# Three low parts of expert weights and the one-hot product of the routing moved from VectorE to GpSimd

## The chip, the cores and the metric

The kernel runs on one core of one Trainium2 chip. The metric is the device time of one execution in microseconds (us). The engines of the core are TensorE (PE, with its weight loads as PEld), VectorE (DVE), ScalarE (ACT), GpSimd (POOL) and SyncE (SP), each with its own instruction stream; they meet at semaphores.

## The reference

The reference is one layer of a graph network on 3125 nodes of width 256: a layer norm, a sum over 50,000 weighted edges with two dense products, a linear attention branch, and a mixture of experts. Only the last part matters here:

```
logits = xf @ gate_w + gate_b            # 3125 x 8
probs = softmax(logits)
top2_vals, top2_idx = top_k(probs, 2)
cw = zeros(N, E).at[arange(N)[:, None], top2_idx].add(top2_vals)
for each expert e:                        # 8 experts, 256 -> 512 -> 256
    h = gelu(xf @ W1[e] + b1[e]);  y = h @ W2[e] + b2[e]
    out = out + cw[:, e] * y
x = x + out
```

## The kernel before

The nodes lie in 25 tiles (NT) of 128 rows. There are three stages. In the first, up to about 550 us, GpSimd gathers edge rows with indirect DMAs (L416), TensorE sums them with one-hot matmuls, and the dense and attention branches run beside that. In the second, the **routing** (about 552 to 592 us), VectorE works out on small tensors which two experts each row takes and where each row goes in a list sorted by expert. In the third, the **experts** (592 to 806 us), 56 tiles of 128 sorted rows (two at a step, 28 steps) are gathered by GpSimd (L1289), transposed, multiplied by W1 of their expert, put through gelu, multiplied by W2 and scattered back (L1295). A short combine ends the kernel.

There is no scheduler: each engine's program is written out by hand in the order in which it runs, and every hand-over is a semaphore. The routing is a chain on VectorE in which `L(...)` makes each operation wait for the one ahead of it. Most of its operations are tensor_tensor with two inputs in SBUF, of 128x200 or smaller.

**Top and low parts.** The experts' weights are used in two float32r parts. For each of seven pieces (`splits`, numbers 0 to 6, each 128x2048) ScalarE copies the top part (`take_top`, L1050), and `take_low` (L1055) subtracts it from the whole to get the low part: a tensor_tensor with two SBUF inputs. Before, GpSimd takes the low parts of pieces 0 and 1 (535.7 to 544.7 us), and VectorE takes the other five: piece 2 while ScalarE computes the exponential, pieces 3 and 4 after `chosen_ready` while TensorE ranks the rows (L1232, L1233), piece 5 ahead of the experts' step 0 and piece 6 right behind it. ScalarE takes the tops of pieces 3 to 6 one after the other from 553 us. TensorE waits for the lows of pieces 0 to 4 ahead of its first expert step and for all of them ahead of the first W2 product (i = 3).

**The one-hots.** The list is inverted by matmuls of one-hots in 10 chunks (c) of 5 tiles, with two buffers (`c % 2`). For a chunk VectorE makes `hit` (128x5x56, L1193: which tile of the list), `hot_row` (128x5x128, L1194: which row in it) and the first half of `hot_tile` as `hit` times the tile numbers (L1196); ScalarE makes its second half from `hit` (L1227). TensorE multiplies five pairs (L1240) when `hots_ready` and `hots_ready_b` say so, and its `hots_used` gives a buffer back to VectorE two chunks later. Behind the last chunk VectorE makes `from_row` and `to_row` (L1204 to L1215), and GpSimd's gathers of step 0 wait for `rows_ready` 3.

Of the kernel before, what the change touches and what calls it, by code (L numbers as in the profile page):

```python
# [7 lines left out]
F32R = mybir.dt.float32r  # L8
# [31 lines left out]
def graph_layer(nc, a, out):  # L40
# [979 lines left out]
    for n in ("var_ready", "std_ready", "inv_ready", "shift_ready", "n2_ready", "n2_T", "n2T_ready",  # L1020
              "logit_ready", "logit_kept", "soft", "chosen_ready", "ranks_ready", "pool_consts", "hots_ready", "inverse",
              "rows_ready",
              "top_taken", "low_by_pool", "low_by_dve", "hots_used", "hits", "hots_ready_b", "xg_split", "he_split", "xg_split_top", "he_split_top", "xg_T", "xgT_ready", "he_ready", "hs_ready", "heT_ready", "gelu_ready", "ye_ready", "y_ready"):
        S[n] = sem(n)


# [9 lines left out]
    part_w1 = lambda k, s: (e_w1[:, k, s], top_w1[k][:, s], low_w1[k][:, s])  # L1036
    part_w2 = lambda c: (e_w2[:, c, :], top_w2[c], low_w2[c])
    splits = [part_w2(0), part_w1(*W1_PIECES[1]), part_w1(*W1_PIECES[0]), part_w1(*W1_PIECES[2]), part_w1(*W1_PIECES[3]), part_w2(1), part_w2(2)]
    POOL_LOWS = 2
    w1_loaded = [sem(f"w1_loaded{n}") for n in range(4)]  # L1040
    w2_loaded = [sem(f"w2_loaded{c}") for c in range(HC)]
    b1_loaded, b2_loaded = sem("b1_loaded"), sem("b2_loaded")
# [9 lines left out]
    def take_low(eng, n):  # L1052
        whole, top, low = splits[n]
        eng.wait_ge(S["top_taken"], n + 1)
        eng.tensor_tensor(low.bitcast(F32R), whole, top, ALU.subtract).then_inc(S["low_by_pool" if n < POOL_LOWS else "low_by_dve"], 1)  # L1055

    xg_loaded = [sem(f"xg_loaded{b}") for b in range(2)]
    y_stored = [sem(f"y_stored{b}") for b in range(2)]
# [42 lines left out]
    def pool_norm(pool):  # L1101
        def ramp(out, pattern, start, by_partition):
            pool.iota(out, pattern=pattern, base=start, channel_multiplier=by_partition, allow_small_or_imprecise_dtypes=True).then_inc(S["pool_consts"], 1)


        ramp(rev[:, :], [[-1, NE]], NE, 0)
        ramp(jt[:, :], [[1, TT]], 0, 0)

        ramp(tile_nr[:, :, :], [[NT, 2], [1, NT]], 1, 0)
        ramp(in_tile[:, :], [[0, 1]], 0, 1)  # L1110

        ramp(no_row[:, :], [[P, TT]], 2 * NP + 1, 1)
        pool.wait_ge(S["row_done"], NT)
        for n in range(POOL_LOWS):
            take_low(pool, n)


    per_e = lambda v, n=NT: v.unsqueeze(2).to_broadcast([P, n, NE])
# [11 lines left out]
    def dve_router(dve):  # L1130
# [3 lines left out]
        dve.wait_ge(S["pool_consts"], 5)  # L1134
        L(red(rmax[:, :], logits[:, :, :], AX.X, ALU.max))
        tt(rtmp[:, :, :], logits[:, :, :], per_e(rmax[:, :]), ALU.subtract).then_inc(S["soft"], 1)
        take_low(dve, POOL_LOWS)
        dve.wait_ge(S["soft"], 2)
        L(red(rmax[:, :], probs[:, :, :], AX.X, ALU.add))
        L(dve.reciprocal(rmax[:, :], rmax[:, :]))  # L1140
# [9 lines left out]
                L(dve.scalar_tensor_tensor(out=probs[:, :, :], in0=picks[:, 0, :, :], scalar=-2.0, in1=probs[:, :, :], op0=ALU.mult, op1=ALU.add))  # L1150
        L(tt(chosen[:, :, :], picks[:, 0, :, :], picks[:, 1, :, :], ALU.add))
        tt(chosen[:, :, :], chosen[:, :, :], per_e(valid[:, :]), ALU.mult).then_inc(S["chosen_ready"], 1)
        for n in range(POOL_LOWS + 1, POOL_LOWS + 3):
            take_low(dve, n)

        dve.wait_ge(S["ranks_ready"], 1)
        L(dve.tensor_copy(run_in[:, :, :].rearrange("p e t -> p t e"), by_e(bank[1][:, 0:TN])))
# [28 lines left out]
        for c in range(2 * CHUNKS):  # L1186
            cut_, b = slice(c * NB, (c + 1) * NB), c % 2
            at = lambda v, n: v.rearrange("p k t -> p (k t)")[:, cut_].unsqueeze(2).to_broadcast([P, NB, n])
            along = lambda lo, n: iota_w[:, lo:lo + n].unsqueeze(1).to_broadcast([P, NB, n])

            if c >= 2:
                dve.wait_ge(S["hots_used"], c - 1)
            tt(hit[:, b], at(place[:, 1], TT), along(1, TT), ALU.is_equal).then_inc(S["hits"], 1)  # L1193
            tt(hot_row[:, b].bitcast(F32R), at(place[:, 0], P), along(0, P), ALU.is_equal)  # L1194
            dve.wait_ge(S["hits"], c + 1)
            tt(hot_tile[:, b, :, 0:TT].bitcast(F32R), hit[:, b], at(tile_nr[:, :, :], TT), ALU.mult).then_inc(S["hots_ready"], 1)  # L1196

        L(tt(past[:, :, :], jt[:, :].unsqueeze(2).to_broadcast([P, TT, NE - 1]), until[:, 0:NE - 1].unsqueeze(1).to_broadcast([P, TT, NE - 1]), ALU.is_ge))
        L(red(t_exp[:, :], past[:, :, :], AX.X, ALU.add))
# [29 lines left out]
    def pe_router(pe):  # L1229
        pe.wait_ge(S["chosen_ready"], 1)  # L1230
        c = chosen[:, :, :].rearrange("p t e -> p (t e)")
        pe.matmul(bank[0][:, 0:TN], before[:, :], c, start=True, stop=True)  # L1232
        pe.matmul(bank[1][:, 0:TN], ones[:, :], c, start=True, stop=True).then_inc(S["ranks_ready"], 1)  # L1233
        for n in range(2 * NT):

            if n % NB == 0:
                pe.wait_ge(S["hots_ready"], n // NB + 1)
                pe.wait_ge(S["hots_ready_b"], n // NB + 1)
            b = n // NB % 2
            ins = pe.matmul(bank[2][:, 0:2 * TT], hot_row[:, b, n % NB, :].bitcast(F32R), hot_tile[:, b, n % NB, :].bitcast(F32R), start=(n == 0), stop=(n == 2 * NT - 1))  # L1240
            if n % NB == NB - 1 and n < 2 * NT - 1:
                ins.then_inc(S["hots_used"], 1)
        ins.then_inc(S["inverse"], 1)
# [65 lines left out]
    def pe_experts(pe):  # L1309
        e_of = {}  # L1310

        def step(i):
            if busy(i, 3):
                for b in range(2):
                    e = e_of[(i - 3) * 2 + b]
                    pe.wait_ge(S["he_split"], (i - 3) * 2 + b + 1)
                    if i == 3 and b == 0:
                        pe.wait_ge(w2_loaded[SPLIT], 16)
                        pe.wait_ge(S["low_by_dve"], len(splits) - POOL_LOWS)
                    if i > 3:  # L1320
                        pe.wait_ge(S["y_ready"], (i - 4) * 2 + b + 1)
                    for c in range(SPLIT):
                        rows_ = slice(c * P, (c + 1) * P)
                        split_product(pe, bank[6 + b][:, 0:D], heT_top[:, b, rows_], heT_low[:, b, rows_], top_w2[c], low_w2[c], ds(e * D, D), c == 0, False)
                    ins = pe.matmul(bank[6 + b][:, 0:D], heT[:, b, SPLIT * P:HE], e_w2[:, SPLIT, ds(e * D, D)], start=False, stop=True)  # L1325
                    ins.then_inc(S["ye_ready"], 1)
            load_experts(mybir.EngineType.PE, e_of, i)
            if busy(i, 2):
                for b in range(2):
                    pe.wait_ge(S["hs_ready"], (i - 2) * 2 + b + 1)  # L1330
                    for c in range(HC):
                        ins = pe.transpose(bank[4 + b][:, c * P:(c + 1) * P], hs[:, b, c * P:(c + 1) * P], ident[:, :])  # L1332
                    ins.then_inc(S["heT_ready"], 1)
            if busy(i, 1):
                for b in range(2):
                    e = e_of[(i - 1) * 2 + b]
                    pe.wait_ge(S["xg_split"], (i - 1) * 2 + b + 1)
                    for k in range(KH):
                        rows_ = slice(k * P, (k + 1) * P)
                        ins = split_product(pe, bank[2 + b][:, 0:HE], xgT_top[:, b, rows_], xgT_low[:, b, rows_], top_w1[k], low_w1[k], ds(e * HE, HE), k == 0, k == KH - 1)  # L1340
                    ins.then_inc(S["he_ready"], 1)
            if busy(i, 0):
                for b in range(2):
                    pe.wait_ge(xg_loaded[b], i * 16 + 16)
                    for h in range(KH):
                        ins = pe.transpose(bank[b][:, h * P:(h + 1) * P], xg[:, b, h * P:(h + 1) * P], ident[:, :])  # L1346
                    ins.then_inc(S["xg_T"], 1)

        pe.wait_ge(S["rows_ready"], 1)
        pe.wait_ge(S["low_by_pool"], POOL_LOWS)  # L1350
        pe.wait_ge(S["low_by_dve"], len(splits) - 2 - POOL_LOWS)
        for i in range(STEPS + 3):
            step(i)

# [22 lines left out]
    def dve_experts(dve):  # L1377
# [30 lines left out]

        dve.wait_ge(S["rows_ready"], 3)
        dve.wait_ge(b2_loaded, 16)  # L1410
        take_low(dve, len(splits) - 2)
        step(0)
        take_low(dve, len(splits) - 1)
        for i in range(1, STEPS + 3):
            step(i)

# [47 lines left out]
    with nc.Block() as block:  # L1464

        @block.sync
        def _(sp):
            sp_prologue(sp)
            sp_graph(sp)
            sp_norm(sp)  # L1470
            sp_combine(sp)

        @block.gpsimd
        def _(pool):
            pool_prologue(pool)
            pool_graph(pool)
            pool_far(pool)
            pool_norm(pool)
            pool_experts(pool)

        @block.scalar
        def _(act):
            act_prologue(act)
            act_graph(act)
            act_router(act)
            act_experts(act)
            act_combine(act)

        @block.vector
        def _(dve):  # L1490
            dve_prologue(dve)
            taken = dve_graph(dve)
            dve_far(dve, taken)
            dve_router(dve)
            dve_experts(dve)
            dve_combine(dve)

        @block.tensor
        def _(pe):
            pe_prologue(pe)  # L1500
            pe_graph(pe)
            pe_far(pe)
            pe_router(pe)
            pe_experts(pe)
# [23 lines left out]
```

## Time and profile before

| what | us |
|---|---|
| median of 3 runs | 848.59 (847.7 to 848.8) |
| the profiled execution, whole | 844.72 |
| its span, first to last instruction | 842.8 |
| TensorE busy in the span | 732.3 (87%) |
| VectorE busy | 542.4 (64%) |
| GpSimd busy | 504.9 (60%) |
| ScalarE busy | 250.5 (30%) |

The profiled execution lies 3.9 us under the median of the timed runs; 1.9 us of its 844.72 lie outside the span. Busy shares over the whole span say little on the routing, 40 us in which TensorE does little: that stretch is read from the timeline.

### The profile page before, as it was taken

Reading aid. Unit: us, or ns where it says so; the run is one execution under the profiler, and the core shown is the slowest. Engines: PE = TensorE matmul, PEld = TensorE weight load, DVE = VectorE, ACT = ScalarE, POOL = GpSimd, SP = SyncE. Lnnn points to the kernel's source line nnn. Section 1 sums busy time; section 2 is a strip of 40 time slices with the busy share of each in tenths; the row PEclk is TensorE's granted clock in tenths of the full one; section 3 lists DMA queues with packets and bytes.
Section 4 is the critical chain, followed back from the end, with each engine's and each line's share of the span. In section 5 each row is a group of like instructions: output and inputs, shape, how many; then the busy total and the mean of one; then the engine's idle time right before and its main releaser. Section 6 shows DMA issues by size and latency. Waiting matters only on the chain.

```text
span 842.8 us, 14633 instructions
## 1 busy us (share of the span) xinstructions
PE 732.3 (87%) x5098; PEld 678.6 (81%) x5098; DVE 542.4 (64%) x1407; ACT 250.5 (30%) x685; POOL 504.9 (60%) x533
## 2 busy tenths in 40 slices
PE   2789999889999999999999999816599999999810
PEld 2579999788999999999999999715488888888810
DVE  6746666636656667666675664289677777777627
ACT  2811111111233333333333222442244444333300
POOL 1177777777777777777777777700455555555300
PEclk9989999959999999999999999855799999999955
DMA  8574444533344343445434365630122222222158
GB/s 249 170 242 130 135 126 129 117 107 105 104 118 117 112 118 113 118 116 162 116 111 114 112 206 164 205 121 0 37 77 76 77 76 75 77 76 75 52 189 279
DMA packets 63036, 103.29 MB, mean 123 GB/s; under 512 B 15226, under 2 KB 43855, under 8 KB 62836
## 3 DMA queue, kind: packets, MB, share of 16 engines
q0 software_dynamic: 24192, 66.09, 26.9%
q1 hardware_dynamic: 35186, 32.45, 12.1%
q10 hardware_dynamic: 3586, 3.80, 1.3%
q8 instruction: 44, 0.72, 0.4%
q14 instruction: 28, 0.23, 0.1%
HBM read 85.21 MB, written 17.09 MB: 121 GB/s over the span
## 4 chain that ended last, share of the span: by engine, by line
PE 68%; POOL 12%; DVE 7%; DMA 5%; issue 5%; SPq 2%; ACT 1%; ACTq 0%; POOLq 0%; DVEq 0%
PE bank L1268 16%; PE bank L429 15%; POOL e_w L416 11%; PE bank L542 9%; PE bank L531 4%; PE bank L1325 3%; PE bank L1332 3%; PE bank L448 2%; PE bank L564 2%; PE bank L454 2%; PE bank L476 2%; PE bank L479 2%; PE bank L463 2%; SPq L1434 2%; PE bank L575 2%
## 5 line engine op out<-in xcount | busy, mean ns | idle before, releaser
L416 POOL DMA_INDIRECT e_w<-xn_rows,c_src x392 | 378.0, 964 | 152.8 <-issue 115.8
L429 PEld LDWEIGHTS bank<-spare,e_w 128*128 128x128 f32 x1568 | 193.8, 198 | 18.0 <-issue 13.3
L429 PE MATMUL bank<-spare,e_w 128*128 128x64 f32 x1568 | 193.1, 278 | 12.4 <-DMA e_w<-xn_rows,c_src 12.4
L1289 POOL DMA_INDIRECT aggT<-xn_rows,from_row x56 | 58.5, 1045 | 113.3 <-PE bank L1346 57.2
L614 DVE TENSOR_TENSOR aggT<-aggT,bank 128x128 f32 x98 | 27.7, 283 | 112.1 <-PE bank L429 71.5
L1268 PE MATMUL bank<-xT_parts,aggT_parts 128*128 x224 | 84.4, 387 | 2.3 <-DVE aggT_parts L1384 2.2
L1365 ACT ACTIVATE aggT<-bank,e_b 128x128 f32<-128x128 f32 x224 | 60.8, 383 | 85.2 <-PE bank L1332 85.2
L1295 POOL DMA_INDIRECT expert_results<-aggT,to_row x56 | 55.5, 990 | 34.3 <-DVE aggT L1395 26.1
L1268 PE MATMUL bank<-mix_w_parts,aggT_parts 128*128 x224 | 74.1, 342 | 0.0
L1382 DVE CAST aggT_parts<-aggT 128x256 fp32r<-128x256 f32 (+1 forms) x112 | 39.6, 354 | 37.7 <-ACT aggT L1365 31.9
L542 PE MATMUL bank<-xT,mix_w 128*128 128x128 f32 x400 | 61.7, 277 | 0.0
L542 PE MATMUL bank<-e_b,mix_w 128*128 128x128 f32 x400 | 61.0, 275 | 0.0
L1384 DVE TENSOR_TENSOR aggT_parts<-aggT,aggT_parts 128x256 fp32r<-128x256 f32 (+1 forms) x112 | 55.1, 492 | 3.9
L542 PEld LDWEIGHTS bank<-xT,mix_w 128*128 128x128 f32 x400 | 53.2, 192 | 0.3
L542 PEld LDWEIGHTS bank<-e_b,mix_w 128*128 128x128 f32 x400 | 52.7, 192 | 0.0
L1268 PEld LDWEIGHTS bank<-xT_parts,aggT_parts 128*128 128x128 f32 x224 | 43.0, 192 | 7.5 <-issue 2.9
L661 DVE TENSOR_SCALAR e_b<-bank 128x512 f32<-128x512 f32 x25 | 17.3, 691 | 48.2 <-PE bank L479 48.2
L1268 PE MATMUL bank<-q_w_parts,aggT_parts 128*128 x168 | 47.7, 284 | 0.0
L531 PE MATMUL bank<-mix_w,spare 128*128 128x256 f32 x200 | 47.4, 380 | 0.0
L1268 PEld LDWEIGHTS bank<-mix_w_parts,aggT_parts 128*128 128x128 f32 x224 | 42.9, 191 | 5.1
L745 DVE RECIPROCAL e_b<-e_b 128x256 f32<-128x256 f32 x25 | 43.6, 1744 | 2.9 <-ACT e_b L829 2.9
L1268 PE MATMUL bank<-e_w_parts,aggT_parts 128*128 x112 | 44.4, 397 | 0.0
(221 smaller groups left out, 1348.3 us busy)
## 6 DMA issues: line engine op xcount, KB each, us to landing
e_w<-xn_rows,c_src POOLq DMA_INDIRECT x392, 2.8
q_w<-in_L_ffn_W SPq DMA_DIRECT2D x4, 1024.0 KB, 6.1
e_w<-in_L_ffn_W SPq DMA_DIRECT2D x4, 1024.0 KB, 5.8
xn_rows<-e_w SPq DMA_DIRECT2D x5, 640.0 KB, 3.3
q_w<-xn_rows SPq DMA_DIRECT2D x25, 128.0 KB, 2.3
xn_rows<-q_w SPq DMA_DIRECT2D x25, 128.0 KB
xres<-in_x SPq DMA_DIRECT2D x4, 640.0 KB, 8.8
e_w<-expert_results SPq DMA_DIRECT2D x5, 512.0 KB, 6.7
```

Source lines behind the costliest of these rows:

```text
L416: pool.indirect_dma_start(out=ring[c % RING], out_offset=None, in_=xn_rows[:, :], in_offset=bass.IndirectOffsetOnAxis(ap=c_src[:, c:c + 1] ...
L429: ins = pe.matmul(win(g)[:, m * WIN:(m + 1) * WIN], ring[s][:, m * P:(m + 1) * P], onehot[:, g % HOTS, j, :], start=(j == 0 and m == 0), s ...
L531: ins = pe.matmul(ps_m2[:, 0:D], hT[:, k, :], w_2[:, k, :], start=(k == 0), stop=(k == H1 // P - 1))
L542: ins = pe.matmul(ps_hid[:, o * P:(o + 1) * P], w_1[:, k, o * P:(o + 1) * P], rhs, start=(k == 0), stop=(k == 2 * KH - 1))
L614: dve.tensor_tensor(v, v, win(g)[:, 0:KH * WIN].rearrange("p (h n) -> p h n", h=KH), ALU.add).then_inc(S["win_added"], 1)
L745: dve_link(dve, dve.reciprocal(den, den))
L1268: ins = pe.matmul(out, x.bitcast(F32R), w[:, columns].bitcast(F32R), start=(first and n == 0), stop=(last and n == len(parts) - 1))
L1289: pool.indirect_dma_start(out=xg[:, b, :], out_offset=None, in_=xn2_rows[:, :], in_offset=bass.IndirectOffsetOnAxis(ap=from_row[:, 2 * i + ...
L1295: pool.indirect_dma_start(out=results[:, :], out_offset=bass.IndirectOffsetOnAxis(ap=to_row[:, 2 * i + b:2 * i + b + 1], axis=0), in_=ye[: ...
L1365: ins = act.activation(heT[:, b, c * P:(c + 1) * P], bank[4 + b][:, c * P:(c + 1) * P], ACT.Gelu, bias=e_b1[:, ds(e * HC + c, 1)])
L1382: dve.tensor_copy(top.bitcast(F32R), whole).then_inc(S[done + "_top"], 1)
L1384: dve.tensor_tensor(low.bitcast(F32R), whole, top, ALU.subtract).then_inc(S[done], 1)
```

## The change

GpSimd now takes the low parts of pieces 0, 1, 4, 5 and 6, VectorE those of 2 and 3. The product L1196 goes to a new function of GpSimd, `pool_hots`, between `pool_norm` and `pool_experts`; it signals with a new semaphore `hots_ready_c`, for which TensorE waits too. `hots_ready` is now given by `hot_row`. No sizes, types or buffers change.

```diff
-    POOL_LOWS = 2
+    POOL_LOWS, DVE_LOWS = (0, 1, 4, 5, 6), (2, 3)
...
-        for n in range(POOL_LOWS):
+        for n in POOL_LOWS:
             take_low(pool, n)
+
+    def pool_hots(pool):
+        for c in range(2 * CHUNKS):
+            b = c % 2
+            numbers = tile_nr[:, :, :].rearrange("p k t -> p (k t)")[:, c * NB:(c + 1) * NB].unsqueeze(2).to_broadcast([P, NB, TT])
+            pool.wait_ge(S["hits"], c + 1)
+            pool.tensor_tensor(hot_tile[:, b, :, 0:TT].bitcast(F32R), hit[:, b], numbers, ALU.mult).then_inc(S["hots_ready_c"], 1)
...
-        take_low(dve, POOL_LOWS)
+        take_low(dve, DVE_LOWS[0])
...
-        for n in range(POOL_LOWS + 1, POOL_LOWS + 3):
-            take_low(dve, n)
+        take_low(dve, DVE_LOWS[1])
...
-            tt(hot_row[:, b].bitcast(F32R), at(place[:, 0], P), along(0, P), ALU.is_equal)
-            dve.wait_ge(S["hits"], c + 1)
-            tt(hot_tile[:, b, :, 0:TT].bitcast(F32R), hit[:, b], at(tile_nr[:, :, :], TT), ALU.mult).then_inc(S["hots_ready"], 1)
+            tt(hot_row[:, b].bitcast(F32R), at(place[:, 0], P), along(0, P), ALU.is_equal).then_inc(S["hots_ready"], 1)
...
                 pe.wait_ge(S["hots_ready_b"], n // NB + 1)
+                pe.wait_ge(S["hots_ready_c"], n // NB + 1)
...
-                        pe.wait_ge(S["low_by_dve"], len(splits) - POOL_LOWS)
+                        pe.wait_ge(S["low_by_pool"], len(POOL_LOWS))
...
-        pe.wait_ge(S["low_by_pool"], POOL_LOWS)
-        pe.wait_ge(S["low_by_dve"], len(splits) - 2 - POOL_LOWS)
+        pe.wait_ge(S["low_by_pool"], len(POOL_LOWS) - 2)
+        pe.wait_ge(S["low_by_dve"], len(DVE_LOWS))
...
-        take_low(dve, len(splits) - 2)
         step(0)
-        take_low(dve, len(splits) - 1)
         for i in range(1, STEPS + 3):
             step(i)
...
             pool_norm(pool)
+            pool_hots(pool)
             pool_experts(pool)
```

GpSimd from `pool_norm` to the experts' second gathers, before. L1055 is `take_low`; `q_w` and `e_w` hold whole pieces, `xT_parts`, `mix_w_parts` and `spare_parts` tops:

```order
L1055 TENSOR_TENSOR q_w_parts<-q_w,xT_parts 128x2048 [waits top_taken,row_done]
L1055 TENSOR_TENSOR e_w_parts<-e_w,xT_parts 128x2048 [waits top_taken]
L1289 DMA aggT<-xn_rows,from_row 128x256 [waits n2_stored2,rows_ready,n2_stored1,n2_stored0]
L1289 DMA aggT<-xn_rows,from_row 128x256
L1289 DMA aggT<-xn_rows,from_row 128x256 [waits xg_T]
```

GpSimd at the same place, after (the "x2" are pieces 1 and 4; L1122 is the product of `pool_hots`):

```order
L1055 TENSOR_TENSOR q_w_parts<-q_w,xT_parts 128x2048 [waits top_taken,row_done]
L1055 TENSOR_TENSOR e_w_parts<-e_w,xT_parts 128x2048 [waits top_taken] x2
L1055 TENSOR_TENSOR q_w_parts<-q_w,mix_w_parts 128x2048 [waits top_taken]
L1055 TENSOR_TENSOR q_w_parts<-q_w,spare_parts 128x2048 [waits top_taken]
L1122 TENSOR_TENSOR aggT_parts<-aggT,tile_nr 128x5x56 [waits hits] x10
L1294 DMA aggT<-xn_rows,from_row 128x256 [waits n2_stored2,rows_ready,n2_stored1,n2_stored0]
```

Three subtractions, each held until ScalarE has the top, and ten products, each held until VectorE has `hit`, now stand ahead of the first gathers.

VectorE in the routing, before, from the end of the choice of experts to the start of the ranks; after this come the ranks and the chunk loop:

```order
L1152 TENSOR_TENSOR aggT<-aggT,valid 128x200 [waits dve]
L1055 TENSOR_TENSOR e_w_parts<-e_w,mix_w_parts 128x2048 [waits top_taken]
L1055 TENSOR_TENSOR e_w_parts<-e_w,xT_parts 128x2048 [waits top_taken]
L1157 COPY aggT<-bank 128x25x8 [waits ranks_ready]
L1159 SCALAR_TENSOR_TENSOR aggT<-aggT 128x200 [waits dve]
```

The same place on VectorE after:

```order
L1159 TENSOR_TENSOR aggT<-aggT,valid 128x200 [waits dve]
L1055 TENSOR_TENSOR e_w_parts<-e_w,mix_w_parts 128x2048 [waits top_taken]
L1163 COPY aggT<-bank 128x25x8 [waits ranks_ready]
L1165 SCALAR_TENSOR_TENSOR aggT<-aggT 128x200 [waits dve]
```

One subtraction less stands ahead of the ranks. In the chunk loop, two rounds on VectorE before:

```order
L1193 TENSOR_TENSOR aggT<-place,iota_w 128x280 [waits hots_used]
L1194 TENSOR_TENSOR aggT_parts<-place,iota_w 128x640
L1196 TENSOR_TENSOR aggT_parts<-aggT,tile_nr 128x5x56 [waits hits]
L1193 TENSOR_TENSOR aggT<-place,iota_w 128x280 [waits hots_used]
L1194 TENSOR_TENSOR aggT_parts<-place,iota_w 128x640
L1196 TENSOR_TENSOR aggT_parts<-aggT,tile_nr 128x5x56 [waits hits]
```

And after:

```order
L1199 TENSOR_TENSOR aggT<-place,iota_w 128x280 [waits hots_used]
L1200 TENSOR_TENSOR aggT_parts<-place,iota_w 128x640
L1199 TENSOR_TENSOR aggT<-place,iota_w 128x280 [waits hots_used]
L1200 TENSOR_TENSOR aggT_parts<-place,iota_w 128x640
```

A chunk is two operations of VectorE instead of three.

## Rows read from the trace of the kernel before

**Rows 1.** Busy time by stretch (columns in the first line), three stretches.
```profile
core 0: us, PE busy (x) PEld busy (x) DVE busy (x) ACT busy (x) POOL busy (x), PEclk, DMA share, GB/s
...
552.00:573.00 21.00, 1.70 (x4) 1.17 (x4) 19.63 (x46) 7.65 (x5) 0.00 (x0) 0.50 0.28 101
573.00:592.00 19.00, 13.16 (x50) 11.41 (x50) 18.48 (x45) 5.29 (x10) 0.00 (x0) 0.50 0.00 0
...
613.00:800.00 187.00, 184.79 (x1201) 165.64 (x1199) 134.54 (x313) 75.13 (x266) 101.31 (x102) 1.00 0.24 73
```
**Rows 2.** Timeline, 554 to 566 us: start us, us, engine line op out<-in [idle before].
```profile
554.82 1.89 ACT L1050 ACTIVATE xT_parts<-e_w 128x2048 fp32r<-128x2048 f32 x1
...
556.68 0.37 DVE L1146 TENSOR_TENSOR aggT<-aggT,rev 128x200 f32<-128x200 f32 x1
...
557.48 0.37 DVE L1148 TENSOR_TENSOR aggT<-rev,rmax 128x200 f32<-128x200 f32 x1
...
558.68 0.37 DVE L1145 TENSOR_TENSOR aggT<-aggT,wts 128x200 f32<-128x200 f32 x1
...
561.93 0.87 PE L1233 MATMUL bank<-aggT,ones 128*128 128x200 f32 x2
563.16 2.28 DVE L1055 TENSOR_TENSOR e_w_parts<-e_w,xT_parts 128x2048 fp32r<-128x2048 f32 x1
565.37 0.57 DVE L1157 COPY aggT<-bank 128x200 f32<-128x200 f32 x1
```
**Rows 3.** Timeline, 572 to 588 us: the first chunk and the end of the last.
```profile
572.77 0.45 DVE L1193 TENSOR_TENSOR aggT<-place,iota_w 128x280 f32<-128x280 f32 x1
573.14 0.82 DVE L1194 TENSOR_TENSOR aggT_parts<-place,iota_w 128x640 fp32r<-128x640 f32 x1
...
573.87 0.44 DVE L1196 TENSOR_TENSOR aggT_parts<-aggT,tile_nr 128x280 fp32r<-128x280 f32 x1
574.23 0.44 DVE L1193 TENSOR_TENSOR aggT<-place,iota_w 128x280 f32<-128x280 f32 x1
574.37 1.14 PEld L1240 LDWEIGHTS bank<-aggT_parts 128*128 128x128 f32 x5 [12.10 <-DVE aggT_parts L1196]
...
587.50 0.56 DVE L1198 TENSOR_TENSOR aggT<-jt,until 128x392 f32<-128x392 f32 x1
```
**Rows 4.** Timeline, 591 to 605 us: the first gathers and what waits for them.
```profile
591.50 2.29 DVE L1055 TENSOR_TENSOR q_w_parts<-q_w,mix_w_parts 128x2048 fp32r<-128x2048 f32 x1
592.30 2.33 POOL L1289 DMA_INDIRECT aggT<-xn_rows,from_row  x1 [47.60 <-DVE from_row L1215]
...
596.42 0.69 PE L1346 MATMUL bank<-ident,aggT 128*128 128x128 f32 x2 [7.46 <-DMA aggT<-xn_rows,from_row]
...
599.49 2.28 DVE L1055 TENSOR_TENSOR q_w_parts<-q_w,spare_parts 128x2048 fp32r<-128x2048 f32 x1
599.88 2.71 POOL L1289 DMA_INDIRECT aggT<-xn_rows,from_row  x1 [0.30 <-issue]
...
604.42 0.44 PE L1346 MATMUL bank<-ident,aggT 128*128 128x128 f32 x2 [0.99 <-DMA aggT<-xn_rows,from_row]
```
**Rows 5.** GpSimd's edge gathers: xcount, duration ns min/median/max, first and last start.
```profile
L416 POOL DMA_INDIRECT e_w<-xn_rows,c_src x392: 942/946/1198, 38.0 to 534.1; - x196
```
**Rows 6.** Timeline of GpSimd, 535 to 545 us: its two subtractions.
```profile
535.71 4.52 POOL L1055 TENSOR_TENSOR q_w_parts<-q_w,xT_parts 128x2048 fp32r<-128x2048 f32 x1
540.20 4.51 POOL L1055 TENSOR_TENSOR e_w_parts<-e_w,xT_parts 128x2048 fp32r<-128x2048 f32 x1
```
**Rows 7.** Timeline, 91 us: VectorE first, GpSimd's index read second.
```profile
91.22 0.42 DVE L673 TENSOR_TENSOR xres<-xres,q_w 128x256 f32<-128x256 f32 x1
91.31 1.15 POOL L416 DMA_INDIRECT e_w<-xn_rows,c_src  x1 [0.30 <-issue]
```
**Rows 8.** Timeline, 66 us: both within 0.03 us.
```profile
65.95 0.48 DVE L601 TENSOR_TENSOR spare<-spare,c_w 128x256 f32<-128x256 f32 x1
65.98 0.95 POOL L416 DMA_INDIRECT e_w<-xn_rows,c_src  x1 [0.30 <-issue]
```
**Rows 9.** The view of group 5, of L601 of VectorE.
```profile
L601 DVE TENSOR_TENSOR spare<-spare,c_w x98: 424/425/486, 34.4 to 526.3; 128x256 f32<-128x256 f32 x98
```

More of the change, by code:

```diff
@@ L1022, in graph_layer @@
               "rows_ready",
-              "top_taken", "low_by_pool", "low_by_dve", "hots_used", "hits", "hots_ready_b", "xg_split", "he_split", "xg_split_top", "he_split_top", "xg_T", "xgT_ready", "he_ready", "hs_ready", "heT_ready", "gelu_ready", "ye_ready", "y_ready"):
+              "top_taken", "low_by_pool", "low_by_dve", "hots_used", "hits", "hots_ready_b", "hots_ready_c", "xg_split", "he_split", "xg_split_top", "he_split_top", "xg_T", "xgT_ready", "he_ready", "hs_ready", "heT_ready", "gelu_ready", "ye_ready", "y_ready"):
         S[n] = sem(n)
@@ L1054, in take_low @@
         eng.wait_ge(S["top_taken"], n + 1)
-        eng.tensor_tensor(low.bitcast(F32R), whole, top, ALU.subtract).then_inc(S["low_by_pool" if n < POOL_LOWS else "low_by_dve"], 1)
+        eng.tensor_tensor(low.bitcast(F32R), whole, top, ALU.subtract).then_inc(S["low_by_pool" if n in POOL_LOWS else "low_by_dve"], 1)
     xg_loaded = [sem(f"xg_loaded{b}") for b in range(2)]
```

## The prediction, made before the changed kernel was run

> **What bounds the kernel now.** Read the busy time by stretch first [rows 1]. From 613 to 800 us TensorE is busy for 184.79 of 187 us at full clock (1.00): no work of GpSimd or VectorE taken away there can help. From 552 to 592 us it is the other way round: VectorE is busy for 19.63 of 21 us and then for 18.48 of 19 us, GpSimd for none of it, and TensorE is granted 0.50 of its clock (its level of 1.2 GHz) after having had almost nothing to do. So the routing is a chain on VectorE, and a microsecond off that chain is a microsecond off the kernel, as is one added.
>
> The timeline shows the chain. The small operations follow each other every 0.40 us, 0.37 us of it busy [rows 2]. After the choice of experts come two subtractions; TensorE's ranks are there at 561.93 + 0.87 = 562.80 us, but the copy that takes them starts only at 565.37, behind the second subtraction, which started at 563.16 [rows 2]. Then the ranks, then ten chunks: the first `hit` starts at 572.77, the operation behind the last chunk at 587.50, so a chunk takes 14.73 / 10 = 1.47 us, 0.36 us of it L1196 (573.87 to 574.23) [rows 3]. TensorE needs 1.14 us for five weight loads of a chunk [rows 3] and waits for VectorE in each. Last come the gathers, the third part of the path: each stands beside a subtraction of VectorE [rows 4].
>
> **The change part by part.**
>
> *Piece 4 off VectorE.* The copy of the ranks can start at 563.16 instead of 565.37; the ranks, at 562.80, are no longer late. **-2.2 us.**
>
> *Pieces 5 and 6 off VectorE.* They do not cost VectorE much: it waits for the gathers anyway. But look at the gathers beside them. One takes 2.33 us and ends at 594.63, which is 0.84 us after the subtraction's end at 593.79; the other takes 2.71 us and ends at 602.59, 0.82 us after its subtraction's end at 601.77 [rows 4]. A gather's instruction alone takes 0.946 us in the median of 392 [rows 5]. So the gather was held until VectorE had finished. Without piece 5 the first gather ends 2.33 - 0.95 = 1.38 us sooner, so does the one behind it, and TensorE, which waits for the data at 596.42, starts that much sooner: **-1.4 us**. Without piece 6 TensorE's wait of 0.99 us at 604.42 goes [rows 4]; behind it TensorE is nearly full: **-1.0 us**. (The instruction is 1.76 us shorter, but only the wait can be won.)
>
> The Trainium skill ("SBUF — State Buffer", Who interferes with whom) tells of a tensor_tensor that did not stall a DMA issued by GpSimd. By that these 2.4 us would stay and the forecast would be 2.4 us higher. The rows differ, and decide.
>
> *Three subtractions on GpSimd during the chain.* This is the term that decides. One takes 4.51 us on GpSimd [rows 6]. The first can start when ScalarE has the top of piece 4, at 554.82 + 1.89 = 556.71 us [rows 2], in the middle of VectorE's choice of experts. If nothing interferes, three take until 556.71 + 3 x 4.51 = 570.2 us, just under the first `hit`, which would now come at 572.77 - 2.2 = 570.6 us. Then this part would cost nothing: that cover is 0.4 us wide.
>
> But does something interfere? Three observations. First, in both cases above GpSimd stood still while VectorE ran an operation with two SBUF inputs. Second, it holds for short ones: an edge gather issued 0.09 us after such an operation of 0.42 us takes 1.15 us instead of 0.95 [rows 5, 7] and ends 0.82 us after the operation, as above. Third, the other way: where the gather's index read falls together with the operation, that one takes 0.48 us, against a median of 0.425 us in 98 [rows 8, 9]. That read is one number per partition, so 0.06 us is all it can hold. A subtraction of 128x2048 reads 4096 numbers per partition for 4.5 us. I read this as exclusion in both directions: who reads first through the shared way keeps it until the instruction ends. No row has a long GpSimd operation beside a VectorE operation with two SBUF inputs, so this is bounded from both sides: 0 us (no hold at all) to the whole of the three subtractions, 3 x 4.51 = 13.5 us.
>
> The Trainium skill (same page and section) states that rule: such a VectorE instruction contends with a GpSimd one that reads SBUF, and whichever issues first has the ports for its whole length. By this rule, the first two observations agree to 0.02 us.
>
> With exclusion: VectorE's L1146 runs to 557.05; GpSimd's first subtraction follows, to 561.56. L1148, due at 557.48 [rows 2], waits until then and runs to 561.93. GpSimd's second one waited for it and runs to 566.44; one more operation of VectorE, to 566.81; GpSimd's third to 571.32. The reduction between is free (one input). VectorE's second L1145, at 558.68 before [rows 2], now starts at 571.32: **+12.6 us**. GpSimd's three in a row without letting VectorE in give about the same (+12 to +13).
>
> *The product on GpSimd.* By size 280/2048 x 4.51 = 0.62 us; as an upper bound twice VectorE's own 0.44 us = 0.88, since 4.51 is twice 2.28. I take 0.66, near the proportional value. VectorE issues `hot_row` right behind `hit`, so GpSimd waits for its end, then VectorE's next `hit` waits for the product: both have two SBUF inputs. A chunk is then 1.47 - 0.36 + 0.66 = 1.77 us instead of 1.47: 10 x 0.30 = **+3.0 us** (+2.6 to +5.2). ScalarE's half of `hot_tile` stays hidden, as before. TensorE's 1.14 us too.
>
> *Queues.* On GpSimd the ten products stand ahead of the gathers of step 0, but the last is needed for `from_row` anyway, so nothing is added. TensorE's new wait for `hots_ready_c` has only the chunks' matmuls behind it. Its wait for all low parts, ahead of its first W2 product, is covered: GpSimd has them by 571 us, 30 us ahead.
>
> **Sum:** -2.2 - 1.4 - 1.0 + 12.6 + 3.0 = +11.0 us. On the profiled execution's own 844.72 us that is 855.7; on the median of 848.59, on which the result will be judged, **859.6 us**.
>
> **The rivals.**
>
> *A. No exclusion of VectorE by GpSimd.* For it: no row shows a VectorE operation held for more than 0.06 us, and the edge stage has hundreds of gathers beside such operations. Against it: a gather's read is tiny. Then the subtractions end at 570.2 and are hidden, a chunk is set by TensorE's 1.14 us with its hand-over, about 1.2 us: 10 x (1.47 - 1.2) = -2.7. Sum: -2.2 - 1.4 - 1.0 - 2.7 = -7.3, **841.3 us**: faster. The point that decides it is whether VectorE's L1148 at 557.48 starts in time beside GpSimd's subtraction. Chance 0.18.
>
> *B. VectorE goes ahead, GpSimd is the one held.* GpSimd's 13.5 us are then stretched by VectorE's two-input operations from 556.7 to 570.6: seven of 0.37 in the choice of experts, a subtraction of 2.28, and some 2.6 us in the ranks, 7.5 us. GpSimd is ready for its first product at 577.7 and has it at 578.4, while VectorE has two chunks ready and waits for a buffer. From there eight more chunks of 1.77 give 592.5 for the end of the last, against 587.50 before: +5.0, less 2.4 for the gathers: +2.6, **851.2 us** (849 to 855, by how fine the two share). For it: the second row of [rows 7] shows GpSimd held by a short operation. Against it: the 0.06 us. Chance 0.15.
>
> *C. It all cancels*, or GpSimd's work lies where it holds nobody: within 1.7 us of 848.6. Nothing points to a balance of terms of 12 us. Chance 0.04.
>
> **How the numbers follow.** The forecast has 0.63. Its own range is made by the terms: the subtractions +12 to +13.5, the chunks +2.6 to +5.2, the gathers -1.0 to -2.4, the ranks -2.2: 848.59 + 10.0 to + 15.5 gives 858.6 to 864.1; it is less, down to 855, if VectorE gets in oftener between GpSimd's instructions. To hold 8 in 10 the range takes in B, down to 849: 849 to 864 holds the forecast's 0.63 and B's 0.15 and a little of C. Left out is A, whose time is on the other side. About 0.2% (1.7 us) is what a measurement of this kernel can tell from no change. Faster by more: A, 0.18. Within: C and the lowest of B, 0.05. Slower by more: 0.77.
>
> **What would show it.** In the changed kernel's timeline from 556 to 572 us: GpSimd's three subtractions at 4.5 us each, and small two-input operations of VectorE that take 4 us or stand that far apart. The copy of the ranks directly behind one subtraction. Chunks at 1.7 to 1.9 us with VectorE and GpSimd alternating. Both first gathers at 0.95 us. Wrong would be: VectorE still at 0.40 us a step beside GpSimd (A), or GpSimd's subtractions stretched to 6 or 7 us (B), or chunks of 1.2 us.

## The result, and the profile after

The changed kernel takes 854.30 us in the median of 10 runs (850.03 to 856.5) against 847.16 us of the kernel before in 10 runs beside it (844.86 to 849.01). The ratio is 1.0084, with a 95% interval of 1.0065 to 1.0103: **7.1 us slower**, 5.5 to 8.7 by the interval. The forecast was 859.6 us, +11.0 us on 848.59.

First the stretches, against [rows 1]. GpSimd, idle there before, is now busy for 13.79 us and then for 11.69, while VectorE is still busy nearly throughout, with fewer operations: 18 instead of 46 in the first 21 us. From 613 to 800 us TensorE is busy nearly throughout at full clock, as before. Columns as in [rows 1]:

```profile
core 0: us, PE busy (x) PEld busy (x) DVE busy (x) ACT busy (x) POOL busy (x), PEclk, DMA share, GB/s
552.00:573.00 21.00, 0.06 (x1) 0.00 (x0) 19.68 (x18) 8.56 (x7) 13.79 (x3) 0.50 0.29 101
573.00:600.00 27.00, 13.73 (x51) 11.91 (x52) 22.90 (x50) 5.29 (x10) 11.69 (x10) 0.50 0.00 0
613.00:800.00 187.00, 186.78 (x1209) 166.92 (x1208) 135.72 (x316) 75.83 (x263) 102.21 (x103) 1.00 0.24 73
```

Now the timeline of the changed kernel, all engines, in three pieces (start us, us, engine, line, operation; L1122 is the product of `pool_hots`, and VectorE's lines are 4 to 7 higher than before):

```profile
557.93 4.64 POOL L1055 TENSOR_TENSOR e_w_parts<-e_w,xT_parts 128x2048 fp32r<-128x2048 f32 x1 [12.39 <-ACT xT_parts L1050]
558.62 4.17 DVE L1155 TENSOR_TENSOR aggT<-rev,rmax 128x200 f32<-128x200 f32 x1
562.53 4.61 POOL L1055 TENSOR_TENSOR q_w_parts<-q_w,mix_w_parts 128x2048 fp32r<-128x2048 f32 x1
562.83 4.54 DVE L1157 SCALAR_TENSOR_TENSOR aggT<-aggT 128x200 f32<-128x200 f32 x1
567.11 4.61 POOL L1055 TENSOR_TENSOR q_w_parts<-q_w,spare_parts 128x2048 fp32r<-128x2048 f32 x1
567.41 0.36 DVE L1151 TENSOR_REDUCE wts<-aggT 128x25 f32<-128x200 f32 x1
567.80 4.14 DVE L1152 TENSOR_TENSOR aggT<-aggT,wts 128x200 f32<-128x200 f32 x1
571.98 0.37 DVE L1153 TENSOR_TENSOR aggT<-aggT,rev 128x200 f32<-128x200 f32 x1
...
576.07 0.57 DVE L1163 COPY aggT<-bank 128x200 f32<-128x200 f32 x1
...
583.48 0.45 DVE L1199 TENSOR_TENSOR aggT<-place,iota_w 128x280 f32<-128x280 f32 x1
583.85 0.82 DVE L1200 TENSOR_TENSOR aggT_parts<-place,iota_w 128x640 fp32r<-128x640 f32 x1
584.01 1.17 POOL L1122 TENSOR_TENSOR aggT_parts<-aggT,tile_nr 128x280 fp32r<-128x280 f32 x1 [12.29 <-DVE aggT L1199]
...
584.58 0.90 DVE L1199 TENSOR_TENSOR aggT<-place,iota_w 128x280 f32<-128x280 f32 x1
...
585.32 1.28 PE L1245 MATMUL bank<-aggT_parts 128*128 128x112 f32 x5 [9.62 <-POOL aggT_parts L1122]
...
586.65 0.45 DVE L1199 TENSOR_TENSOR aggT<-place,iota_w 128x280 f32<-128x280 f32 x1 [0.43 <-PE bank L1245]
586.88 1.29 PE L1245 MATMUL bank<-aggT_parts 128*128 128x112 f32 x5 [0.27 <-POOL aggT_parts L1122]
...
588.21 0.45 DVE L1199 TENSOR_TENSOR aggT<-place,iota_w 128x280 f32<-128x280 f32 x1 [0.37 <-PE bank L1245]
...
598.82 1.01 DVE L1202 TENSOR_TENSOR aggT<-jt,until 128x392 f32<-128x392 f32 x1
...
600.88 0.22 DVE L1208 TENSOR_SCALAR list_tmp<-bank 128x56 f32<-128x56 f32 x1 [0.22 <-PE bank L1245]
...
604.20 0.99 POOL L1294 DMA_INDIRECT aggT<-xn_rows,from_row  x1 [4.79 <-DVE from_row L1219]
...
607.05 0.69 PE L1351 MATMUL bank<-ident,aggT 128*128 128x128 f32 x2 [6.21 <-DMA aggT<-xn_rows,from_row]
...
610.44 0.95 POOL L1294 DMA_INDIRECT aggT<-xn_rows,from_row  x1 [0.30 <-issue]
```

Read the first eight lines in pairs. GpSimd's subtraction starts at 557.93 and ends at 562.57; VectorE's L1155, an operation of 0.37 us with two SBUF inputs, starts at 558.62 and ends at 562.79, 0.22 us after GpSimd. GpSimd's next subtraction has started by then, at 562.53; L1157 goes the same way, and then L1152. Between them a reduction (one input, 567.41) takes its usual 0.36 us beside GpSimd's instruction. These are the three holds of the forecast: 4.17, 4.54 and 4.14 us in place of 0.37. The Trainium skill ("SBUF — State Buffer", Who interferes with whom) has it that a VectorE instruction with two SBUF inputs and a GpSimd one that reads SBUF exclude each other; by that rule, these six rows agree.

The chunks look different. Only the second `hit` is held (584.58, 0.90 us instead of 0.45), and L1202 behind the last chunk (1.01 us instead of 0.56). From the third chunk on a `hit` takes its usual 0.45 us, but VectorE has waited 0.37 to 0.43 us for TensorE to give the buffer back, and TensorE in turn has waited for GpSimd's product (586.88).

The stages below are differences of start times of the same operations in the two timelines. The start of the choice (L1135, now L1142) and the tail vary from kernel to kernel by up to 5 us and 2 us without any tie to the edits (starts from 550.8 to 556.0 us over all kernels here), so they are kept apart.

| stage, us | before | after | difference | forecast |
|---|---|---|---|---|
| start of the choice to the copy of the ranks | 13.51 | 23.07 | +9.6 | +10.4 (+12.6 - 2.2) |
| copy of the ranks to the first `hit` | 7.40 | 7.41 | 0.0 | 0 |
| first `hit` to the first reading of the inverse | 16.22 | 17.40 | +1.2 | +3.0 |
| that to the first gather | 3.31 | 3.32 | 0.0 | 0 |
| first gather to the ninth | 24.69 | 22.71 | -2.0 | -2.4 |
| sum | | | **+8.8** | **+11.0** |

The spans differ by 8.7 us (851.5 and 842.8): in these two executions the choice starts 1.1 us later after the change, and the tail behind the ninth gather is 1.2 us shorter. The timed medians differ by 7.1, and 8.8 is just outside their interval; what takes the 1.7 us between the profiled pair and the timed runs was not found.

### The profile page after: what moved, and what is told of

The parts are those of the page before. It is cut to its first block, busy times and chain, and to the rows that moved or that the text cites. A ratio compares the mean times of both kernels' runs of the same rounds, so it can differ in the third digit from the quotient of the medians.

```text
span 851.5 us, 14633 instructions
## 1 busy us (share of the span) xinstructions
PE 727.1 (85%) x5098; PEld 674.5 (79%) x5098; DVE 546.0 (64%) x1394; ACT 250.5 (29%) x685; POOL 528.9 (62%) x546
## 4 chain that ended last, share of the span: by engine, by line
PE 72%; POOL 8%; DVE 8%; DMA 5%; issue 3%; SPq 2%; ACT 1%; ACTq 0%; POOLq 0%; DVEq 0%
PE bank L429 17%; PE bank L1273 16%; PE bank L542 10%; POOL e_w L416 7%; PE bank L531 4%; PE bank L1330 3%; PE bank L448 3%; PE bank L1337 3%; PE bank L564 3%; PE bank L454 2%; PE bank L476 2%; PE bank L479 2%; DMA e_w<-xn_rows,c_src 2%; PE bank L575 2%; PE bank L463 2%
## 5 line engine op out<-in xcount | busy, mean ns | idle before, releaser
L1294 POOL DMA_INDIRECT aggT<-xn_rows,from_row x56 | 55.9, 998 | 71.1 <-PE bank L1351 57.8
```

The lines of the kernel that those rows point to most:

```text
L1294: pool.indirect_dma_start(out=xg[:, b, :], out_offset=None, in_=xn2_rows[:, :], in_offset=bass.IndirectOffsetOnAxis(ap=from_row[:, 2 * i + ...
```

## The experiments

All medians stand beside runs of the kernel before in the same series. Stages are measured as in the table above.

**e1, only the subtractions on GpSimd.** The product goes back to VectorE:

```diff
-            pool_hots(pool)
...
+            dve.wait_ge(S["hits"], c + 1)
+            tt(hot_tile[:, b, :, 0:TT].bitcast(F32R), hit[:, b], at(tile_nr[:, :, :], TT), ALU.mult).then_inc(S["hots_ready"], 1)
```

> The lows of pieces 4, 5 and 6 on GpSimd, the product of the chunks back on VectorE. Theory (exclusion by long GpSimd reads is the cost): the choice of experts +11.8 us, the ranks -2.2, the first gathers -2.0, the chunks 0, so +7.6 us against the kernel before, about 854.8; three small VectorE operations of 4 to 4.6 us, chunks at 1.47 us. Rival (the two parts of the change only cost together, because the product finds GpSimd busy): under +3 us.

Measured: 853.88 us against 847.0, ratio 1.0062 (1.0039 to 1.0085), so 3.3 to 7.2 us slower; the +7.6 that was expected lies just above. The choice takes 23.07 us (+9.6), the chunks 14.74 as before, first to ninth gather -1.5: +8.0 us, of the +8.8 of the whole change. The subtractions alone carry most of the loss; the rival falls.

**e2, only the product on GpSimd.** The subtractions are all where they were before.

> Only the product of the chunks on GpSimd, all lows as before. Theory: the chunks alone change, by the +1.2 us that the trace of the changed kernel has from the first hit to the inverse; about 848.4 us, chunks at 1.58 us, VectorE waiting for hots_used. Rival (the forecast's +3.0, 1.77 us a chunk): 850.2. Rival (the product on GpSimd is a gain when nothing else is moved): under 847.

Measured: 847.13 us against 847.0, ratio 0.9995 (0.9977 to 1.0012). In the timeline the chunks and the inverse take 17.41 us, +1.2, all else as before. The timed runs exclude the forecast's +3.0 and show no gain; +1.2 us (0.14%) lies just above their interval.

**e3, GpSimd writes and reads nothing.** In the changed kernel the three subtractions become memsets of the same tile, three for each piece, about 1.84 us each. The edit in short:

```diff
-            take_low(pool, n)       # pieces 4, 5 and 6
+            pool.memset(low, 0.0)   # three times, each behind the one before
```

> The changed kernel, with GpSimd's three subtractions on pieces 4, 5 and 6 replaced by three memsets each of the same tile (it writes, it reads nothing; the low parts of these pieces are zero, so three correction terms are left out). GpSimd is then busy for about 5 us a piece. Theory (only a GpSimd instruction that reads SBUF holds VectorE's operations with two SBUF inputs): no VectorE operation above 0.6 us in the choice of experts, so 11.8 us less than the changed kernel, about 842.5 us. Rival (any long GpSimd instruction holds VectorE): as the changed kernel, about 854.

Measured: 848.55 us against 847.0, ratio 1.001 (0.9995 to 1.0026). That is 5.8 us less than the changed kernel, but 6 us more than the theory had. The timeline (all engines) shows why:

```profile
560.88 5.53 POOL L1122 MEMSET e_w_parts<- 128x2048 f32 x3 [15.03 <-ACT xT_parts L1050]
...
561.60 0.37 DVE L1165 TENSOR_TENSOR aggT<-rev,rmax 128x200 f32<-128x200 f32 x1
...
566.36 11.02 POOL L1122 MEMSET q_w_parts<- 128x2048 f32 x6
...
569.50 0.55 DVE L1181 TENSOR_SCALAR count<-count 128x8 f32<-128x8 f32 x1
570.08 1.83 DVE L1182 CAST count_i<-count 128x8 int32<-128x8 f32 x1
571.94 1.73 DVE L1183 TENSOR_SCALAR count_i<-count_i 128x8 int32<-128x8 int32 x1
573.71 1.83 DVE L1184 CAST ntile<-count_i 128x8 f32<-128x8 int32 x1
575.57 0.17 DVE L1185 TENSOR_TENSOR_SCAN until<-ntile 128x8 f32<-128x8 f32 x1
```

In the choice no operation is held (L1165 takes 0.37 us beside GpSimd's memset), and the stage takes 11.31 us: the -2.2 of piece 4 and nothing else. But later four tiny operations of 128x8 with one input, two CASTs and two TENSOR_SCALARs, each 0.17 us before, take 0.55 + 1.83 + 1.73 + 1.83 = 5.94 us, +5.3. GpSimd's six memsets take 11.02 / 6 = 1.84 us each, and by this even spacing each of the four operations ends within 0.04 us of the end of a memset (the first at 570.05, the memset at 570.04); the two-input scan behind them takes 0.17. The stages sum to -2.2 + 5.3 + 1.2 - 2.3 = +2.0 us. So there are two kinds of exclusion: GpSimd's reads against VectorE's second input, and a GpSimd instruction that only writes against these CASTs and TENSOR_SCALARs. The theory was right on the first and had nothing on the second. The Trainium skill (same page and section) names both pairs: two SBUF inputs against a GpSimd instruction that reads SBUF, and cast, copy and tensor_scalar against GpSimd when they run in a mode with two ports. With the second pair the four long rows agree, if the four ran in such a mode; no row here shows an operation's mode.

**e4, GpSimd reads one input.** One tensor_scalar by zero in place of each of the three subtractions. The edit in short:

```diff
-            take_low(pool, n)       # pieces 4, 5 and 6
+            pool.tensor_scalar(low.bitcast(F32R), whole, 0.0, None, ALU.mult).then_inc(S["low_by_pool"], 1)
```

> The changed kernel, with GpSimd's three subtractions on pieces 4, 5 and 6 replaced by one tensor_scalar each (multiply by zero: one input read, one output; three correction terms are left out). Theory (any GpSimd read excludes, for the length of its instruction): VectorE operations with two inputs held three times for about the length of the GpSimd instruction, at an estimated 1.8 to 2.3 us each, +4 to +6 us in the choice of experts. Rival (only a GpSimd instruction with two inputs excludes): none held.

Measured: 851.23 us against 847.0, ratio 1.005 (1.0032 to 1.0068).

```profile
555.70 5.49 POOL L1119 TENSOR_SCALAR e_w_parts<-e_w 128x2048 fp32r<-128x2048 f32 x1 [9.86 <-ACT xT_parts L1050]
...
556.38 3.29 DVE L1159 TENSOR_TENSOR aggT<-rev,rmax 128x200 f32<-128x200 f32 x1
...
561.16 12.07 POOL L1119 TENSOR_SCALAR q_w_parts<-q_w 128x2048 fp32r<-128x2048 f32 x2
...
561.70 3.31 DVE L1159 TENSOR_TENSOR aggT<-rev,rmax 128x200 f32<-128x200 f32 x1
...
568.54 3.39 DVE L1169 TENSOR_TENSOR_SCAN aggT<-aggT 128x200 f32<-128x200 f32 x1
...
572.97 0.30 DVE L1175 TENSOR_SCALAR count<-count 128x8 f32<-128x8 f32 x1
```

Three two-input operations are held, as the theory says, so a single input read by GpSimd is enough. Two of them fall in the choice, which takes 3.7 us more than before, just under the +4 to +6 that was expected; the third falls behind the copy of the ranks. Two details are off. GpSimd needs 5.49 us (and 12.07 for two) where I had guessed 1.8 to 2.3; it is slower than the subtraction with two inputs. And the hold does not last to its end: the first operation ends at 559.67, the instruction at 561.19, 1.5 us later, and two-input operations run at their usual 0.37 us in between; the third ends 1.3 us before GpSimd's last instruction (571.93 against 573.23). The one-input TENSOR_SCALAR at 572.97, 0.17 us before, ends at 573.27, with that instruction. So here the hold on second inputs ended early and the one on this form did not; why, and only with this instruction, stays open.

**e5, three one-hot buffers** on top of e2 (`b=2` and `c % 2` become 3, and VectorE waits for `hots_used` from c = 3 on).

> The kernel with the product alone on GpSimd, and three one-hot buffers instead of two. Theory (VectorE and GpSimd exclude each other): VectorE no longer waits for hots_used, but its next hit waits for the product instead; in the changed kernel's second chunk, which had no buffer to wait for, hot_row to hot_row would have been about 1.57 us, so a chunk stays at 1.55 to 1.65 us. Rival (the two buffers bound the chunk at 1.58 us, and exclusion costs nothing there): TensorE's 1.3 us a chunk, 2.5 us less in all.

Measured: 846.51 us against 846.45, ratio 1.0004 (0.9982 to 1.0027).

```profile
580.89 0.90 DVE L1200 TENSOR_TENSOR aggT<-place,iota_w 128x280 f32<-128x280 f32 x1
...
581.71 0.81 DVE L1201 TENSOR_TENSOR aggT_parts<-place,iota_w 128x640 fp32r<-128x640 f32 x1
...
581.87 1.17 POOL L1122 TENSOR_TENSOR aggT_parts<-aggT,tile_nr 128x280 fp32r<-128x280 f32 x1 [0.39 <-DVE aggT L1200]
582.45 0.90 DVE L1200 TENSOR_TENSOR aggT<-place,iota_w 128x280 f32<-128x280 f32 x1
```

VectorE has no wait for a buffer left, and a chunk still takes 1.56 us (580.89 to 582.45): now every `hit` from the second on takes 0.90 us instead of 0.45, held by GpSimd's product. A hold costs 0.45 us, and 1.47 - 0.36 + 0.45 = 1.56. So with two buffers it is the wait for TensorE that shows (1.58 us a chunk), and without it the exclusion takes its place at nearly the same length; more buffers alone win nothing.

**e6, one subtraction on GpSimd.** The kernel before with `POOL_LOWS = (0, 1, 4)`.

> The kernel before with the low part of piece 4 alone moved to GpSimd. Theory (one GpSimd subtraction holds one VectorE operation to its own end): one operation of about 4.2 us instead of 0.37, +3.8, less the 2.2 us of the subtraction: from the start of the choice of experts to the ranks +1.6 us against the kernel before. Rival (the holds come from three subtractions standing back to back): +0 to -2.2 us.

Measured in the timeline: the choice takes 15.11 us, +1.60, and one operation is held:

```profile
560.00 4.64 POOL L1055 TENSOR_TENSOR e_w_parts<-e_w,xT_parts 128x2048 fp32r<-128x2048 f32 x1 [14.27 <-ACT xT_parts L1050]
...
560.69 4.18 DVE L1148 TENSOR_TENSOR aggT<-rev,rmax 128x200 f32<-128x200 f32 x1
```

That is the theory's number; holds come one by one. The timed runs (845.66 against 846.45, ratio 0.9986, 0.9966 to 1.0007) don't show the +1.6 us, 0.19%, which lies outside their interval: the median is 2.4 us below what the stages say, more than the 1.7 us of the main result. What +1.6 us costs in time is thus not shown; the hold itself is.

**e7, the gathers without subtractions beside them.** The kernel before, with the low parts of pieces 5 and 6 set to zero by ScalarE in its idle time:

```diff
+            act.activation(splits[n][2].bitcast(F32R), splits[n][0], ACT.Copy, scale=0.0)
...
-        take_low(dve, len(splits) - 2)
         step(0)
-        take_low(dve, len(splits) - 1)
```

> The kernel before without VectorE's subtractions on pieces 5 and 6; ScalarE fills these low parts with zeros while it is idle in the routing (two correction terms are left out). Theory (these subtractions hold GpSimd's gathers): from the first gather to the fifth 2.0 us less, all else equal; about 845 us. Rival (they are hidden behind TensorE's own wait): within 0.3 us of the kernel before, 847.

Measured: 843.98 us against 846.45, ratio 0.9969 (0.9952 to 0.9986); first to fifth gather 10.87 us, 2.0 less than the 12.83 before. To the ninth gather it is 1.8 less. The gathers' term is shown, in the other direction of the same exclusion: VectorE first, GpSimd second. That it is the gather's read of its index that is held was not tested by itself.

**e8, the same work of VectorE at other times.** Nothing goes to GpSimd but a memset of one column as a mark:

```diff
-        for n in range(POOL_LOWS + 1, POOL_LOWS + 3):
-            take_low(dve, n)
+        take_low(dve, 3)
...
         gather(0)
+        pool.memset(mark[:, :], 0.0).then_inc(S["gathers_out"], 1)
...
-        take_low(dve, len(splits) - 2)
+        dve.wait_ge(S["gathers_out"], 1)
+        take_low(dve, 4)
         step(0)
-        take_low(dve, len(splits) - 1)
+        take_low(dve, 5)
+        step(1)
+        take_low(dve, 6)
```

> The kernel before with VectorE's subtractions moved in time and none moved to GpSimd: piece 4 out of the choice of experts to the place behind from_row, started only when GpSimd has issued both first gathers (a one-element memset behind them signals that), piece 5 behind step 0, piece 6 behind step 1. Theory: the ranks -2.2 us; the first gathers -1.4 us, of which the later start of the subtraction gives back about 0.7 on VectorE's first split; steps 1 and 2 within 1 us either way; about 844 us. Rival (piece 6 behind step 1 holds a gather or a split on TensorE's path): the gain at the gathers is lost, 845 to 847.

Measured: 846.19 us against 846.45, ratio 0.9991 (0.9973 to 1.0009). The choice gives its 2.2 us (11.30), but first to fifth gather takes 13.82 instead of 12.83, and fifth to ninth 0.5 more. The time is the rival's (845 to 847), for another reason in the main: I had overlooked a wait. TensorE waits for piece 4 ahead of its first transposes. (A gather is held too, the one at 601.71 to 2.94 us, beside piece 5.)

```profile
596.00 2.29 DVE L1055 TENSOR_TENSOR e_w_parts<-e_w,xT_parts 128x2048 fp32r<-128x2048 f32 x1 [3.36 <-POOL mark L1303]
...
599.10 1.08 PE L1348 MATMUL bank<-ident,aggT 128*128 128x128 f32 x4 [8.97 <-DVE e_w_parts L1055]
```

The first transposes start 5.6 us behind the gather at 593.48, where it was 4.1 before.

**e9, that wait moved** to the first W1 product.

> The kernel of e8 with one more edit: TensorE's wait for the low parts of pieces 2 to 4 stands ahead of its first W1 product (step 1) instead of ahead of its first transposes (step 0), which do not need them. Theory (in e8 that wait held the first transposes until VectorE's late subtraction ended): from the first to the fifth gather about 12.4 us instead of e8's 13.8 (first split about 0.7 us behind the changed kernel's, the fourth gather held as before), so with the ranks' -2.2 about 2.5 us less than the kernel before: 844.2. Rival (VectorE's late subtraction itself is too late): no better than e8, 846.

Measured: 844.48 us against 846.24, ratio 0.9987 (0.9972 to 1.0003). First to fifth gather takes 12.20 us, as expected, but fifth to ninth 15.45 instead of 11.86. Timeline of GpSimd and TensorE, then the stretches (columns as in [rows 1]):

```profile
599.15 2.97 POOL L1290 DMA_INDIRECT aggT<-xn_rows,from_row  x1 [0.30 <-issue]
...
606.41 2.97 POOL L1290 DMA_INDIRECT aggT<-xn_rows,from_row  x1 [0.30 <-issue]
...
611.18 0.44 PE L1350 MATMUL bank<-ident,aggT 128*128 128x128 f32 x2 [2.07 <-DMA aggT<-xn_rows,from_row]
```

```profile
603.00:608.00 5.00, 4.92 (x24) 4.00 (x23) 3.67 (x6) 3.32 (x9) 2.54 (x2) 0.83 0.13 45
608.00:613.00 5.00, 2.93 (x16) 2.46 (x15) 4.69 (x11) 1.67 (x6) 2.45 (x2) 0.85 0.09 26
613.00:618.00 5.00, 5.00 (x29) 4.53 (x29) 0.86 (x3) 1.18 (x5) 2.85 (x3) 0.80 0.29 84
618.00:623.00 5.00, 5.00 (x35) 4.53 (x34) 4.37 (x11) 1.65 (x6) 2.05 (x3) 1.00 0.16 52
```

Pieces 5 and 6 on VectorE each hold a gather to 2.97 us; for the second TensorE waits 2.07 us. In stretches of 1 us its granted clock is at the full level (2.4 GHz) from about 604.7 us; from 609 to 611 TensorE is busy for 0.11 us; from about 611.5 to 615.0 us the clock is back at the lower level (1.2 GHz), which makes the averages of 0.85 and 0.80, and then full again. This is one execution, of 847.28 us, and the median of the 12 runs is 2.8 us lower. Its stages sum to +0.8 us against the kernel before, the medians to -1.8; how often the clock falls back is not shown.

**e10, piece 5 gated as well**, by a second mark behind the gathers of step 1.

> The kernel of e9 with VectorE's subtraction on piece 5 held until GpSimd has issued both gathers of step 1 too. Theory: no gather is held in the first two steps (all at 0.95 us), but VectorE copies the first W1 result later; from the first to the fifth gather 11.8 to 12.5 us; within 0.6 us of e9 either way. Rival (only the held gather matters): 1.0 us less than e9.

Measured: 844.07 us against 846.24, ratio **0.9971** (0.9957 to 0.9985): 2.2 us faster than the kernel before in the medians (1.3 to 3.6 by the interval), and so faster than both kernels. Against e9 it is 0.4 us less, within the 0.6 that was expected and too little to be told from none.

```profile
595.12 2.29 DVE L1055 TENSOR_TENSOR e_w_parts<-e_w,xT_parts 128x2048 fp32r<-128x2048 f32 x1 [3.37 <-POOL mark L1303]
...
597.33 0.29 DVE L1387 CAST aggT_parts<-aggT 128x256 fp32r<-128x256 f32 x1
...
598.78 0.95 POOL L1290 DMA_INDIRECT aggT<-xn_rows,from_row  x1 [0.30 <-issue]
...
599.87 2.29 DVE L1055 TENSOR_TENSOR q_w_parts<-q_w,mix_w_parts 128x2048 fp32r<-128x2048 f32 x1 [1.13 <-POOL mark L1311]
602.08 0.68 DVE L1408 COPY aggT<-bank 128x512 f32<-128x512 f32 x1
```

No gather is held, all of the first six take 0.94 to 1.08 us; first to fifth takes 11.17 us, 1.7 less than before, less than the 11.8 I expected. The price is VectorE's first split, at 597.33 behind the subtraction, and its copy at 602.08. The stages sum to -2.2 - 1.7 + 0.5 = -3.4 us, 1.2 more than the medians gained.

## Why the prediction was right or wrong, step by step

- **The sign and its cause were right.** GpSimd's reads hold VectorE's operations with two SBUF inputs: seen in the changed kernel, gone in e3, there with one input in e4, and one hold for one subtraction in e6. Rival A (no exclusion) and rival B (VectorE goes ahead) did not come about: GpSimd's subtractions take 4.61 to 4.64 us against 4.51, VectorE's small operations over 4.
- **Piece 4 off VectorE, -2.2 us:** 576.07 - 571.98 = 4.09 us from the second L1153 to the copy of the ranks, against 565.37 - 559.08 = 6.29 before. As forecast.
- **Three subtractions, +12.6 us:** the holds are 3.80 + 4.17 + 3.77 = 11.7 us. The order was as forecast, GpSimd and VectorE by turns. The size was 0.9 us too high: I had put the whole 0.37 us of each held operation between two of GpSimd's instructions. In the trace these stand back to back, from 557.93 to 571.72 us, and each held operation ends 0.22 us after the one that held it: 2 x 0.37 and 0.15 us less.
- **The product, +3.0 us:** it measured +1.2. **This is the step that failed in size.** The forecast put the whole product, 0.66 us, between two operations of VectorE. But GpSimd's product ends only 0.51 us behind `hot_row` (585.18 against 584.67), and where it holds VectorE's next `hit` it costs 0.45 us (e5). The forecast also called TensorE's part hidden, and with two buffers it is not: product, TensorE's multiplication and the next `hit` follow each other through a buffer, so VectorE waits for TensorE, and a chunk takes 1.58 us from the third on. Half of the +1.2 us lies in the ten chunks and half behind them, where L1202 is held to 1.01 us. The range given, +2.6 to +5.2, did not hold it, since both of its ends took the product as all exposed.
- **The gathers, -2.4 us:** -2.0 (e7: 2.0 to the fifth, 1.8 to the ninth). The first transposes start 1.3 us sooner behind the gather, 1.4 was forecast. But TensorE's granted clock stays at the lower level until 613.6 us, 6.6 us behind these transposes instead of 5.8, so 10 products of W1 run at that level instead of 8. They follow each other every 0.43 us there and every 0.23 at full clock; by that estimate this took back 0.4 us, which the forecast had not counted.
- **The whole:** +11.0 against +7.1 in the medians. The forecast lay above by the 0.9 and the 1.8 us of the two terms, less the 0.4 of the gathers; the rest is the 1.7 us between stages and timed runs that stay open. The range that the terms themselves gave, +10.0 to +15.5 (858.6 to 864.1), holds neither the +7.1 nor the stages' +8.8; the measured time lies in 849 to 864 because that range had been widened to take in rival B, which did not come about.

## What to carry to other kernels

Before an elementwise operation goes to GpSimd because GpSimd is idle, look at what VectorE runs in that stretch: if it is a chain of operations with two SBUF inputs, each long GpSimd instruction that reads SBUF stops it, and piece 4, 2.2 us on VectorE's path, came back on the same path as a hold of 3.8 us. In this kernel such work was better left on VectorE and put where VectorE waits anyway, and behind GpSimd's DMA issues rather than beside them (e10). And before a step is moved later, list every wait for its semaphore, not only the one that needs the data (e8).

## What was not expected of the hardware

- GpSimd memsets of 128x2048, which read nothing, held VectorE's CAST and TENSOR_SCALAR of 128x8 for up to 1.83 us each, and its two-input operations not at all (e3).
- A GpSimd tensor_scalar of 128x2048 with one input took 5.5 to 6.0 us, the tensor_tensor with two 4.5 to 4.6; and its hold on VectorE's second input ended 1.3 to 1.5 us before its end (e4).
- A gather held to 2.97 us beside a subtraction of VectorE, instead of 0.95, left TensorE waiting for 2.07 us, and behind this wait its granted clock was at the lower level again for about 3.5 us (e9, in one execution).
